# Self-attention of a decoder layer: projections in steps 0, 2, 3 and 4, residuals first, high parts on ScalarE, negated minima, and the end of the rotation on VectorE

## The chip, the cores and the metric

The kernel runs on one core of one Trainium2 chip. The metric is the time on the device in microseconds (us). The engines are PE (TensorE; PEld is its weight load), DVE (VectorE), ACT (ScalarE), POOL (GpSimd) and SP (SyncE, which here only issues transfers).

## The reference

One decoder layer is computed for `x` of shape (4, 1024, 256): self-attention with a residual and a row normalisation, a cross-attention on 77 context rows with a residual and a normalisation, and a feed-forward part with fake quantisation. Only the self-attention is touched:

```
q = (x @ wq.T + bq).reshape(B, S, 16, 64).transpose(0, 2, 1, 3)   # k and v alike
q, k = rope(q, k)               # x * cos + rotate(x) * sin, pairs (even, odd) along the 64
scores = einsum('bhqd,bhkd->bhqk', q, k);  scores = where(causal, -inf, scores)
attn = softmax(scores / sqrt(64));  out = einsum('bhqk,bhkd->bhqd', attn, v)
return out.reshape(B, S, 1024) @ wo.T + bo
```

## The kernel before, in words

`attention` works through 16 **groups** (4 batches of 4 groups); a group i is 4 heads of one batch. A group is two **pairs** of heads: pair n = 2i (called even, p = 0) and pair n = 2i + 1 (odd, p = 1). A pair takes 6 **steps** m = 0..5 (`STEPS`). In each step PE computes two units of score blocks for pair n (`scores`, L464), subtracts each query's maximum with a small matmul (`shift`, L472), and multiplies the two units of the step before with the values (`weigh`, L488). ACT takes the exponentials (`exponentials`, L596), POOL zeroes the corner of the blocks on the diagonal (`mask_probs`, L867) and adds the exponentials up by columns (`add_probs`, L885 and L888). `weigh` of a diagonal unit waits for POOL's mask.

Beside this main work, other work is spread over the same steps:

- **Maxima of the next pair.** PE computes its scores once more in 9 chunks (`max_chunk`, L431), ACT copies each to bfloat16 (`copy_chunk`, L570; three buffers, so copy k waits for the reduction of chunk k - 3), and DVE adds the causal mask in 5 of them (L734) and reduces all (L740, L745). `negate` (L751, L754) then makes the negated row of maxima, and `max_row` (L443) on PE, at the end of step 5, waits for it. The next pair's scores are shifted with that row, copied by ACT (`copy_row`, L561).
- **Projections of the next group.** In the even pair four units of q and k (`project_qk`, L374 to L378) in steps 0, 1, 4 and 5; ACT copies each to `staged` (L578, two buffers), DVE rotates it with four instructions (`rotate`, L675 and L679), and POOL ends the rotation with two more (`turn`, L904 and L905). In the odd pair the output projection of the group before (`project_out`, L415) in steps 0 and 1, which DVE adds to `y` (`residual`, L782, and L776 for the bias in the first group of a batch), and the values (`project_v`, L399 to L401) in steps 4 and 5.
- **Precision.** Weights and x are split in a high part (`split`, L685, a cast to fp32r) and a low part (L687), both on DVE; raw pieces are loaded by SP in three buffers (`load_piece`, L281), in the order of `split_order`.
- **Sums.** `sums` (L500) in step 1, copied by ACT (`spread_sums`, L610), which then issues two transfers (L615); DVE inverts (`invert`, L759), SP stores and broadcasts them (`spread_inverses`, L295 and L299), DVE multiplies (`normalise`, L767). `row_statistics` and `normalise_rows` (L789, L799) are DVE's work on the batch before, in odd pairs.

What sets the order: every engine runs its instructions in the order written. PSUM has three slots of two banks, and `slot_order` lists all uses of them (score units, chunks, projections, sums, the row); use k waits for the reader of use k - 3 (`wait_slot`). So a late copy on ACT, or a late `residual` on DVE, stops PE. `FULL_AT` and `CHUNKS_AT` place projections and chunks in steps.

Of the kernel before, what the change touches and what calls it, by code (L numbers as in the profile page):

```python
# [11 lines left out]
ALU = mybir.AluOpType  # L12
ACT = mybir.ActivationFunctionType
# [22 lines left out]
CHUNKS_AT = [range(0, 0), range(0, 2), range(2, 4), range(4, 6), range(6, 9), range(0, 0)]  # L36
LAST_CHUNKS = max(m for m in range(STEPS) if len(CHUNKS_AT[m]))
# [36 lines left out]

def slot_order():
# [3 lines left out]
    for n in range(PAIRS):  # L79
        i, p = divmod(n, 2)  # L80
        for m in range(STEPS):
            chunks = [("max", n + 1, c) for c in CHUNKS_AT[m]] if n + 1 < PAIRS else []
            order += [("s", n, 2 * m), ("s", n, 2 * m + 1)]
            if m != CHUNKS_LAST:
                order += chunks
            if FULL_AT[p][m]:
                kind, u = FULL_AT[p][m]
                if kind == "out" and i:
                    order.append(("out", i - 1, u))
                if kind != "out" and i + 1 < GROUPS:  # L90
                    order.append((kind, i + 1, u))
            if m == 1 and n:
                order.append(("den", n - 1, 0))
            if m == CHUNKS_LAST:
                order += chunks
            if m == STEPS - 1 and n + 1 < PAIRS:
                order.append(("row", n + 1, 0))
# [4 lines left out]
def split_order():  # L102

    order = [("x", 0, piece) for piece in range(X_PIECES)] + [("qk", 1, kt) for kt in range(KT)]
    for i in range(GROUPS):
        if i + 2 < GROUPS:
            order += [("qk", i + 2, kt) for kt in range(KT)]
        if i + 1 < GROUPS:
            order.append(("v", i + 1, 0))
# [5 lines left out]
def attention(nc, dram, y, psum):  # L115

    ctx = ExitStack()
    with ctx:
# [30 lines left out]
        maxes = sb("maxes", [P, 2, TT + TT // 2])  # L149
        maxa, maxb = maxes[:, :, 0:TT], maxes[:, :, TT:]  # L150
# [52 lines left out]
        s_mcomb = sem("max_combined")  # L203
# [64 lines left out]
        def _(sp):  # L268
# [51 lines left out]
            for i in range(GROUPS):  # L320
# [4 lines left out]
                if i % NG == 3 and i // NG + 1 < B:  # L325
                    load_piece("x", i // NG + 1, X_PIECES - 1)
                if i == 0:
                    sp.dma_start(wo[:, :, :], dram["wo"][0]).then_inc(s_wo, 16)
                else:
                    spread_inverses(n - 1)  # L330
                if i + 2 < GROUPS:
                    for kt in range(KT):
                        load_piece("qk", i + 2, kt)
                if i + 1 < GROUPS:
                    load_piece("v", i + 1, 0)
# [2076 lines left out]
```

## Time and profile before

| | |
|---|---|
| median of 3 runs | 2283.23 us (2282.40 to 2283.68) |
| the profiled execution: its time, its span | 2283.46 us, 2281.6 us |
| PE, share of the span | 82% |
| DVE | 74% |
| POOL | 61% |
| ACT | 56% |

The time of an execution holds about 2 us around the span. Self-attention takes about the first 1415 us of it. Times in the profile are microseconds from the start of the span. In a row of the timeline the columns are start, duration, engine, line, operation, output and inputs with partitions x elements, and the number of instructions merged; behind it, in brackets, the idle time of the engine before it and what ended that idle time ("issue" stands for a wait that the profile puts down to nothing).

### The profile page before, as it was taken

The numbers are of one execution on the slowest core, as the hardware profiler recorded it, in microseconds if no ns is written. First come the engines' busy times: TensorE is split into PE (matmuls) and PEld (weight loads), VectorE is DVE, ScalarE is ACT, GpSimd is POOL, SyncE is SP. The second block draws the span as 40 slices with busy tenths as digits, with TensorE's granted clock in tenths as the row PEclk, the third lists the DMA queues.
The fourth block names the chain that finished last, engine by engine and source line by source line (L and its number), as shares of the span: only waits on it lengthen the run. The fifth ranks groups of instructions, "written<-read, shape, count | busy, mean of one in ns | idle before, by whom it ended". The sixth has DMA issues, their size and how long they took to land. (4 is left out here: it accounts for less than half of the span.)

```text
span 2281.6 us, 42244 instructions
## 1 busy us (share of the span) xinstructions
PE 1881.6 (82%) x16902; PEld 1121.2 (49%) x16907; DVE 1679.5 (74%) x2309; ACT 1276.4 (56%) x1657; POOL 1398.6 (61%) x1066
## 2 busy tenths in 40 slices
PE   6899899898898998898988987578888788884566
PEld 3345445445444544444544543456666566663332
DVE  6777886877877768768768753558768868678676
ACT  3464564464464565555545653076865756874375
POOL 2776776776766767757767766226553653555247
PEclk8999999999999999999999999789898888897796
DMA  6122122122122212221221120200000000100002
GB/s 207 41 51 52 48 70 52 47 52 52 47 52 58 50 38 63 51 55 47 52 52 47 43 52 24 63 2 7 3 2 7 2 2 2 43 3 1 2 1 74
DMA packets 57506, 92.32 MB, mean 40 GB/s; under 512 B 25312, under 2 KB 35552, under 8 KB 53344
## 3 DMA queue, kind: packets, MB, share of 16 engines
q1 hardware_dynamic: 48096, 89.36, 15.6%
q8 instruction: 134, 2.20, 0.4%
q10 hardware_dynamic: 9216, 0.27, 0.2%
q14 instruction: 60, 0.49, 0.1%
HBM read 51.33 MB, written 4.46 MB: 24 GB/s over the span
## 5 line engine op out<-in xcount | busy, mean ns | idle before, releaser
L888 POOL TENSOR_TENSOR acc<-acc,probs 128x1024 f32<-128x1024 f32 (+3 forms) x320 | 578.3, 1807 | 42.1 <-ACT probs L596 13.6
L464 PE MATMUL psum<-operands 64*128 64x512 f32 (+3 forms) x1536 | 318.2, 519 | 54.9 <-ACT chunks L570 34.6
L596 ACT ACTIVATE probs<-psum 128x1024 f32<-128x1024 f32 (+3 forms) x384 | 291.2, 813 | 108.6 <-PE psum L472 108.6
L488 PE MATMUL psum<-probs,vals 128*64 128x512 f32 (+3 forms) x1536 | 305.0, 519 | 42.7 <-issue 38.1
L570 ACT ACTIVATE chunks<-psum 128x1024 bf16<-128x1024 f32 x288 | 278.2, 1025 | 91.2 <-PE psum L431 46.8
L1446 ACT ACTIVATE onehot<-psum 128x1024 bf16<-128x1024 f32 x320 | 323.0, 1038 | 1.4 <-PE psum L1256 1.4
L1274 PE MATMUL psum<-pieces,onehot 128*128 128x64 bf16 x7680 | 292.2, 200 | 25.3 <-ACT vs L1453 18.8
L1853 POOL TENSOR_TENSOR vs<-vs,wgt 128x1280 f32<-128x1280 f32 x64 | 156.3, 2442 | 250.0 <-DVE wgt L1697 249.9
L1274 PEld LDWEIGHTS psum<-pieces,onehot 128*128 128x128 bf16 x7680 | 263.7, 102 | 88.8 <-issue 46.1
L675 DVE SCALAR_TENSOR_TENSOR turned<-staged,bqk,rot 128x512 f32<-128x512 f32 x128 | 156.5, 1262 | 184.4 <-ACT staged L578 178.0
L740 DVE TENSOR_REDUCE maxes<-chunks 128x2 f32<-128x1024 bf16 (+1 forms) x224 | 262.7, 1216 | 14.5 <-ACT chunks L570 4.2
L734 DVE TENSOR_TENSOR chunks<-chunks,later 128x512 bf16<-128x512 bf16 (+1 forms) x160 | 169.3, 1058 | 105.5 <-ACT chunks L570 105.5
L464 PEld LDWEIGHTS psum<-operands 64*128 64x128 f32 x1536 | 127.0, 185 | 190.0 <-ACT chunks L570 106.8
L867 POOL TENSOR_SCALAR_AFFINE_SELECT probs<-probs 128x256 f32<-128x256 f32 x256 | 131.0, 528 | 129.9 <-ACT probs L596 129.8
L1663 DVE TENSOR_TENSOR prod<-psum,xq 128x320 f32<-128x320 f32 x256 | 123.9, 489 | 110.6 <-PE psum L1274 105.5
L1256 PE MATMUL psum<-i0T,near 32*128 32x512 bf16 x640 | 132.3, 414 | 80.0 <-ACT onehot L1446 73.6
L1453 ACT ACTIVATE vs<-psum 128x320 f32<-128x320 f32 x256 | 115.0, 449 | 148.8 <-DVE prod L1663 148.2
L488 PEld LDWEIGHTS psum<-probs,vals 128*64 128x64 f32 x1536 | 97.1, 140 | 194.6 <-issue 183.9
L885 POOL COPY acc<-probs 128x1024 f32<-128x1024 f32 x64 | 68.3, 1068 | 200.1 <-ACT probs L596 200.1
L578 ACT ACTIVATE staged<-psum 128x1024 f32<-128x1024 f32 x64 | 65.6, 1025 | 179.8 <-PE psum L378 158.9
L415 PE MATMUL psum<-wo,ctxT 128*128 128x256 f32 x512 | 127.9, 406 | 27.4 <-DVE y L782 15.9
L904 POOL TENSOR_TENSOR turned<-turned,staged 128x512 f32<-128x512 f32 x64 | 100.9, 1577 | 68.5 <-DVE staged L679 68.5
(228 smaller groups left out, 3443.9 us busy)
## 6 DMA issues: line engine op xcount, KB each, us to landing
operands<-turned SPq DMA_DIRECT2D x124, 256.0 KB, 4.2
rden<-inverse_rows SPq DMA_DIRECT2D x64, 256.0 KB, 3.9
raw<-in_wqk SPq DMA_DIRECT2D x30, 256.0 KB, 4.6
y<-in_x SPq DMA_DIRECT2D x1, 4096.0 KB, 19.3
wo<-in_wo SPq DMA_DIRECT2D x16, 256.0 KB, 2.6
out<-res SPq DMA_DIRECT2D x16, 256.0 KB, 2.1
raw<-in_wv SPq DMA_DIRECT2D x15, 256.0 KB, 4.9
raw<-in_xT SPq DMA_DIRECT2D x12, 256.0 KB, 4.7
```

Source lines behind the costliest of these rows:

```text
L464: nc.tensor.matmul(dst[:, hh, 0:width], ops[n % 2][rows, 1, kt * P:(kt + 1) * P].bitcast(F32), ops[n % 2][rows, 0, a:a + width].bitcast(F3 ...
L488: last = nc.tensor.matmul(obank[rows, hf, a - hf * BANK:BANK], vals[i % 2][:, kt, 2 * p + hh, :], probs[u % PBUF][:, hh, 0:width], start=k ...
L570: nc.scalar.activation(chunks[k % MBUF][:, :, :], slot("max", n, c)[:, :, :], ACT.Copy).then_inc(s_mcopy, 1)
L596: nc.scalar.activation(probs[u % PBUF][:, :, 0:width], slot("s", n, u)[:, :, 0:width], ACT.Exp, scale=1.0 / D ** 0.5).then_inc(s_exp, 1)
L675: V.scalar_tensor_tensor(out=dst, in0=x, scalar=b, in1=table[:, tok], op0=ALU.add, op1=ALU.mult)\
L734: V.tensor_tensor(block, block, mask, ALU.add).then_inc(s_mmask, 1)
L740: V.reduce_max(maxes[:, :, place_of[0]:place_of[-1] + 1:step], src[:, :, 0:len(parts) * width].rearrange("p h (k q) -> p h k q", q=width), ...
L888: G.tensor_tensor(dst, dst, src, ALU.add).then_inc(s_acc, 1)
L1256: last = nc.tensor.matmul(bc[m % 2][:, hf * BANK:(hf + 1) * BANK], near[row:row + Q, NK * j + k, :], i0T[row:row + Q, hp // 2, :], start=T ...
L1274: last = nc.tensor.matmul(out, onehot[:, n % 2, k, tok:tok + P], pieces[b % 2][p][:, h, :, :].rearrange("p (s c) d -> p s (c d)", s=2), st ...
L1446: A.activation(onehot[:, n % 2, k, :], bc[m % 2], ACT.Relu).then_inc(s_oh, 1)
L1853: G.tensor_tensor(v, v, w.broadcast_to([P, TT * NK * 2, HD]), ALU.mult).then_inc(s_wm, 1)
```

## The change

Lists of steps; c0 to c8 are the chunks:

| | before | after |
|---|---|---|
| even pair, steps 0..5, projections | qk0, qk1, -, -, qk2, qk3 | qk0, -, qk1, qk2, qk3, - |
| even pair, chunks | -, 2, 2, 2, 3, - | -, 3, 2, 2, 2, - |
| odd pair, projections | out0, out1, -, -, v0, v1 | out0, out1, v0, -, v1, - |
| odd pair, chunks | -, 2, 2, 2, 3, - | -, -, 3, 3, 3, - |

`step_uses` now gives the order in a step to all engines: chunks and then the projection, except in step 1 (projection, chunks but the last, sums, last chunk) and in step 2 of odd pairs (projection first). `sums` stays in step 1.

- The two instructions of `turn` go from POOL into `rotate` on DVE (8 a group).
- The cast of each split goes from DVE to ACT (`high_x`, `high_qk`, `high_v`); DVE keeps the subtraction (`low`). The pieces of v are loaded before those of q and k. For a new batch ACT casts two pieces of x in step 3 of an odd pair, and two after its last step; SP now issues the load of the fourth piece behind the other three.
- ACT copies the chunks with a scale of -1, DVE takes minima, and `negate` is one instruction instead of two.
- DVE: `residual` comes first in steps 0 and 1 of the odd pair, ahead of the splits and the statistics; the bias is added in steps 4 and 5 of the first group's odd pair (`add_bias`). `rotate` comes behind the maxima of its step, and in step 4 behind `negate` and `normalise`.
- In the prologue the low parts of q and k for group 1, which were made in pair 0, are made before the first maxima, behind ACT's casts.

```diff
-CHUNKS_AT = [range(0, 0), range(0, 2), range(2, 4), range(4, 6), range(6, 9), range(0, 0)]
+CHUNKS_AT = [[range(0, 0), range(0, 3), range(3, 5), range(5, 7), range(7, 9), range(0, 0)],
+             [range(0, 0), range(0, 0), range(0, 3), range(3, 6), range(6, 9), range(0, 0)]]
-FULL_AT = [[("qk", 0), ("qk", 1), None, None, ("qk", 2), ("qk", 3)],
-           [("out", 0), ("out", 1), None, None, ("v", 0), ("v", 1)]]
-CHUNKS_LAST = 1
+FULL_AT = [[("qk", 0), None, ("qk", 1), ("qk", 2), ("qk", 3), None],
+           [("out", 0), ("out", 1), ("v", 0), None, ("v", 1), None]]
...
+def step_uses(n, m):
+
+    full = full_at(n, m)
+    chunks = [("max", n + 1, c) for c in CHUNKS_AT[n % 2][m]] if n + 1 < PAIRS else []
+    if m == 1:
+        sums = [("den", n - 1, 0)] if n else []
+        return ([full] if full else []) + chunks[:-1] + sums + chunks[-1:]
+    if m == 2 and n % 2:
+        return ([full] if full else []) + chunks
+    return chunks + ([full] if full else [])
...
+                if i + 1 < GROUPS:
+                    load_piece("v", i + 1, 0)
                 if i + 2 < GROUPS:
                     for kt in range(KT):
                         load_piece("qk", i + 2, kt)
-                if i + 1 < GROUPS:
-                    load_piece("v", i + 1, 0)
...
                 spread_inverses(n)
                 if i % NG == 2 and i // NG + 1 < B:
-                    for piece in range(X_PIECES - 1):
+                    for piece in range(X_PIECES):
                         load_piece("x", i // NG + 1, piece)
...
-                nc.scalar.activation(chunks[k % MBUF][:, :, :], slot("max", n, c)[:, :, :], ACT.Copy).then_inc(s_mcopy, 1)
+                nc.scalar.activation(chunks[k % MBUF][:, :, :], slot("max", n, c)[:, :, :], ACT.Copy, scale=-1.0)\
+                  .then_inc(s_mcopy, 1)
+
+            def high_x(b, piece):
+
+                hf, kt = divmod(piece, KT)
+                k = pieces["x", b, piece]
+                if b:
+                    act.wait_ge(s_raw[(k - X_PIECES) % RAW], 16 * ((k - X_PIECES) // RAW + 1))
+                    act.wait_ge(s_qk_done, QK_UNITS * NG * b)
+                    act.wait_ge(s_v_done, V_UNITS * (NG * b - 1) + hf + 1)
+                    src = raw[(k - X_PIECES) % RAW][:, :]
+                else:
+                    act.wait_ge(s_first[hf], 16)
+                    src = xT[:, kt, HALVES[hf]]
+                nc.scalar.activation(xT_hi[:, kt, HALVES[hf]], src, ACT.Copy).then_inc(s_high, 1)
...
+            for piece in range(X_PIECES):
+                high_x(0, piece)
+            for kt in range(KT):
+                high_qk(1, kt)
             for c in range(NCH):
                 copy_chunk(0, c)
...
+                    if p == 1 and m == 0 and i + 1 < GROUPS:
+                        high_v(i + 1)
+                    if p == 1 and m == 1 and i + 2 < GROUPS:
+                        for kt in range(KT):
+                            high_qk(i + 2, kt)
...
                     if m == 3:
                         copy_out(n, 0)
+                    if new_x and m == 3:
+                        for piece in range(KT):
+                            high_x(i // NG + 1, piece)
+                if n + 1 < PAIRS:
+                    copy_row(n + 1)
+                if new_x:
+                    for piece in range(KT, X_PIECES):
+                        high_x(i // NG + 1, piece)
...
+                dve.wait_ge(s_term, TERMS * m + 4)
+                V.tensor_tensor(tu[:, 0, :], tu[:, 0, :], od, ALU.subtract).then_inc(s_rot, 1)
+                V.tensor_tensor(tu[:, 1, :], tu[:, 1, :], ev, ALU.add).then_inc(s_rot, 1)
+
+            def low(src, hi, lo, k):
                 dve.wait_ge(s_high, k + 1)
                 V.tensor_tensor(lo, src, hi.bitcast(F32), ALU.subtract).then_inc(s_split, 1)
...
-                V.tensor_tensor(maxa[:, :, TT // 2:TT], maxa[:, :, TT // 2:TT], maxb[:, :, :], ALU.max).then_inc(s_mcomb, 1)
-                dve.wait_ge(s_mcomb, n + 1)
                 dve.wait_ge(s_row, n)
-                V.tensor_scalar(negz[:, :, :, 0], maxa[:, :, :], -1.0, None, ALU.mult).then_inc(s_neg, 1)
+                V.tensor_tensor(negz[:, :, :, 0], lows[:, :, 0:TT], lows[:, :, TT:], ALU.min).then_inc(s_neg, 1)
...
                 for m in range(STEPS):
...
+                    for kind, k, u in step_uses(n, m):
+                        if kind == "max":
+                            maximum(k, u)
+                        elif kind == "out":
+                            residual(k, u)
+                    if m == 2 and n:
+                        invert(n - 1)
+                    if m == LAST_CHUNKS:
+                        if n + 1 < PAIRS:
+                            negate(n + 1)
+                        if n:
+                            normalise(n - 1)
+                    if full_at(n, m) and full_at(n, m)[0] == "qk":
+                        rotate(i + 1, full_at(n, m)[2])
+                    if p == 1 and m == 0 and i + 1 < GROUPS:
+                        low_v(i + 1)
...
-            def turn(i, u):
-
-                m = QK_UNITS * i + u
-                hf, qk = divmod(u, 2)
-                tu = turned[:, :, qk, hf * BANK:(hf + 1) * BANK]
-                pool.wait_ge(s_term, TERMS * (m + 1))
-                G.tensor_tensor(tu[:, 0, :], tu[:, 0, :], staged[m % 2][:, 1, :], ALU.subtract).then_inc(s_rot, 1)
-                G.tensor_tensor(tu[:, 1, :], tu[:, 1, :], staged[m % 2][:, 0, :], ALU.add).then_inc(s_rot, 1)
```

## Rows read from the trace of the kernel before

**Rows 1.** The page's first part: busy us, share of the span, instructions.
```profile
PE 1881.6 (82%) x16902; PEld 1121.2 (49%) x16907; DVE 1679.5 (74%) x2309; ACT 1276.4 (56%) x1657; POOL 1398.6 (61%) x1066
```
**Rows 2.** Timeline of ACT: the first, third and 31st of 32 row copies.
```profile
54.58 1.02 ACT L561 ACTIVATE bias<-psum 128x1024 bf16<-128x1024 f32 x1 [5.62 <-PE psum L443]
...
136.38 1.02 ACT L561 ACTIVATE bias<-psum 128x1024 bf16<-128x1024 f32 x1
...
1352.26 1.02 ACT L561 ACTIVATE bias<-psum 128x1024 bf16<-128x1024 f32 x1
```
**Rows 3.** Busy time by stretch: stretch, length, engines, granted clock, DMA share, GB/s.
```profile
477.26:517.27 40.01, 37.36 (x221) 19.26 (x217) 29.36 (x31) 24.43 (x30) 29.75 (x24) 1.00 0.15 38
...
517.27:563.96 46.69, 40.80 (x253) 22.80 (x249) 37.94 (x52) 22.45 (x28) 32.69 (x26) 0.96 0.28 60
...
261.55:305.71 44.16, 39.06 (x252) 22.32 (x249) 36.99 (x38) 22.45 (x28) 30.95 (x24) 1.00 0.34 81
```
**Rows 4.** Timeline of PE, pairs 10 and 11: three of the waits.
```profile
494.11 1.13 PE L464 MATMUL psum<-operands 64*128 64x512 f32 x4 [1.16 <-ACT chunks L570]
...
527.36 3.14 PE L488 MATMUL psum<-probs,vals 128*64 128x512 f32 x8 [2.46 <-issue]
531.55 3.72 PE L415 MATMUL psum<-wo,ctxT 128*128 128x256 f32 x16 [1.06 <-DVE y L782]
```
**Rows 5.** Timeline of POOL at the start of pair 11.
```profile
525.00 1.71 POOL L905 TENSOR_TENSOR turned<-turned,staged 128x512 f32<-128x512 f32 x1
526.66 1.40 POOL L867 TENSOR_SCALAR_AFFINE_SELECT probs<-probs 128x256 f32<-128x256 f32 x2
```
**Rows 6.** Timeline of DVE: a first rotation's start, then DVE work with POOL idle.
```profile
484.29 1.56 DVE L675 SCALAR_TENSOR_TENSOR turned<-staged,bqk,rot 128x512 f32<-128x512 f32 x2 [11.23 <-ACT staged L578]
...
668.45 0.69 DVE L687 TENSOR_TENSOR xT_low<-raw,xT_high 128x512 fp32r<-128x512 f32 x1
669.06 1.41 DVE L675 SCALAR_TENSOR_TENSOR turned<-staged,bqk,rot 128x512 f32<-128x512 f32 x2
...
670.50 1.42 DVE L679 SCALAR_TENSOR_TENSOR staged<-staged,bqk,rot 128x512 f32<-128x512 f32 x2
```
**Rows 7.** Timeline of POOL and DVE, pair 10: the two engines at once.
```profile
488.92 1.28 POOL L904 TENSOR_TENSOR turned<-turned,staged 128x512 f32<-128x512 f32 x1
490.16 1.72 POOL L905 TENSOR_TENSOR turned<-turned,staged 128x512 f32<-128x512 f32 x1
497.76 2.35 POOL L888 TENSOR_TENSOR acc<-acc,probs 128x1024 f32<-128x1024 f32 x1
...
489.92 2.50 DVE L675 SCALAR_TENSOR_TENSOR turned<-staged,bqk,rot 128x512 f32<-128x512 f32 x2 [1.56 <-ACT staged L578]
...
498.38 2.02 DVE L734 TENSOR_TENSOR chunks<-chunks,later 128x512 bf16<-128x512 bf16 x1 [1.03 <-ACT chunks L570]
...
641.83 5.72 DVE L740 TENSOR_REDUCE maxes<-chunks 128x2 f32<-128x1024 bf16 x5
```
**Rows 8.** Busy time by stretch of 4 us in pair 1.
```profile
99.00:103.00 4.00, 0.49 (x10) 0.26 (x6) 3.93 (x6) 1.53 (x4) 2.40 (x2) 1.00 0.00 0
103.00:107.00 4.00, 2.70 (x8) 1.12 (x10) 3.66 (x4) 0.00 (x0) 3.85 (x5) 0.57 0.64 127
```
**Rows 9.** Pair 13: inversion, a copy of ACT, the load of x; the page's landing time.
```profile
640.58 0.24 DVE L759 RECIPROCAL rcol<-dcol 128x16 f32<-128x16 f32 x1
...
639.93 0.60 ACT L604 ACTIVATE osum<-psum 128x512 f32<-128x512 f32 x1
...
643.60 1.52 SPq L281 DMA_DIRECT2D raw<-in_xT  x3
...
raw<-in_xT SPq DMA_DIRECT2D x12, 256.0 KB, 4.7
```
**Rows 10.** Prologue: SP's first raw loads, DVE's first mask of a chunk.
```profile
37.56 1.08 SPq L281 DMA_DIRECT2D raw<-in_wqk  x2
...
38.65 0.42 DVE L734 TENSOR_TENSOR chunks<-chunks,later 128x512 bf16<-128x512 bf16 x1
```

More of the change, by code:

```diff
@@ L72, with full_at @@
 MASKED = [c for c in range(NCH) if causal_corners(c)]
+def full_at(n, m):
+    i, p = divmod(n, 2)
+    if not FULL_AT[p][m]:
+        return None
+    kind, u = FULL_AT[p][m]
+    if kind == "out":
+        return (kind, i - 1, u) if i else None
+    return (kind, i + 1, u) if i + 1 < GROUPS else None
+def step_uses(n, m):
[7 more added lines that the diff above has]
+    return chunks + ([full] if full else [])
 def slot_order():
@@ L79, in slot_order @@
     for n in range(PAIRS):
-        i, p = divmod(n, 2)
         for m in range(STEPS):
[L82 to L97, printed above, removed]
+            order += [("s", n, 2 * m), ("s", n, 2 * m + 1)] + step_uses(n, m)
+        if n + 1 < PAIRS:
+            order.append(("row", n + 1, 0))
     order.append(("den", PAIRS - 1, 0))
@@ L626, in _ @@
                 i, p = divmod(n, 2)
+                new_x = p == 1 and i % NG == 2 and i // NG + 1 < B
                 for m in range(STEPS):
@@ L805, in _ @@
             for piece in range(X_PIECES):
-                split_x(0, piece)
+                low_x(0, piece)
+            for kt in range(KT):
+                low_qk(1, kt)
             dve.wait_ge(s_const, 16 * 3)
-            dve.wait_ge(s_set, 6)
+            dve.wait_ge(s_set, 7)
             spread_value_bias()
@@ L815, in _ @@
                 i, p = divmod(n, 2)
+                new_x = p == 1 and i % NG == 2 and i // NG + 1 < B
                 for m in range(STEPS):
[L817 to L824 removed]
@@ L853, in _ @@
+                if new_x:
+                    for piece in range(KT, X_PIECES):
+                        low_x(i // NG + 1, piece)
             invert(PAIRS - 1)
@@ L915, in _ @@
             pool.wait_ge(s_set, 6)
-            for u in range(QK_UNITS):
-                turn(0, u)
+            G.memset(lows[:, :, :], 1e38).then_inc(s_set, 1)
             for n in range(PAIRS):
@@ L920, in _ @@
                 for m in range(STEPS):
-                    if p == 1 and m == 0 and i + 1 < GROUPS:
-                        turn(i + 1, QK_UNITS - 1)
                     for u in (2 * m, 2 * m + 1):
@@ L2350, in lay_attention @@
     o["ident"] = np.eye(128).astype(bf)
-    o["later"] = np.where(i[None, :] > i[:, None], -1e30, 0).astype(bf)
+    o["later"] = np.where(i[None, :] > i[:, None], 1e30, 0).astype(bf)
     o["rot"] = rope_tables()
```

168 lines of the change are left out of this document (66 added, 102 removed).

## The prediction, made before the changed kernel was built or run

> **What bounds the kernel now.** The page's first part has PE at 82% of the span, DVE at 74% [rows 1], too close to decide by shares, so I read the attention pair by pair. The 32 row copies of ACT mark the pairs: 14 groups, pairs 2 to 29, take 1352.26 - 136.38 = 1215.9 us, 86.85 a group [rows 2]. An even pair takes 40.0, which leaves some 46.8 for the odd one in the mean; pair 11 (46.7) is such a pair, and pair 5 (44.2) a lean one at full clock [rows 3]. PE's waits in the timeline say why. In an even pair PE is idle for 40.0 - 37.4 = 2.6 us [rows 3], all of it waits for slots, when short chunk matmuls outrun ACT's copies (1.16 the longest) [rows 4]; odd pairs have the same. Odd pairs alone wait 2.46 us and more in step 1 for POOL's masks, since POOL first ends a late rotation [rows 4, 5], and in pair 11 another 1.06 for the residual, which stands on DVE behind splits and statistics [rows 4]. In the odd pair all of this is what the change attacks.
>
> **Odd pair.** `turn` is gone from POOL, residuals come first. From lean pair 5, 44.2, which waits for masks too but for no residual, I take 2.46 for the masks, and 0.7 for slots: by laying out the new order of uses with these rows' durations I find waits of 0.4, 0.5, 0.4 and 0.6 (third chunk behind the copied values, then two units and v1 behind chunk copies) instead of 2.6 in sum. So 41.0, against 46.8. The statistics, the low parts and the normalised rows now lie between the second residual at 14 and the first maximum at 23, where DVE has some 7 us free; if that cover goes, it is a wait like the residual's 1.06 now. The casts are 3 x 0.60 on ACT [rows 9], which is 22 of 47 us busy [rows 3]; nothing.
>
> **Even pair.** Here the change puts work where there was room before. What DVE must now finish ahead of the row of maxima is three rotations of six instructions (before: two of four), all maxima, and `negate`. Counted from the pair's first score:
> - The first rotation starts at 484.29 - 477.26 = 7.0 [rows 3, 6].
> - Free of POOL, a rotation costs 2 x 1.41 + 2 x 0.69 = 4.2 [rows 6]; three cost 12.6. Nine chunks cost 12.8: 1.14 a reduction (5.72 for five) [rows 7] and some 0.5 for each of five masks [rows 10]. The inversion and `negate` take 0.5 [rows 9]. Sum 32.9.
> - Not free: a mask started at 498.38 beside POOL's sum of 497.76 took 2.02 instead of 0.42, ending just behind it, and two rotation instructions beside two of `turn` took 2.50 instead of 1.41, one of theirs for one of POOL's; five reductions beside POOL took no longer [rows 7, 10]. So each of POOL's sums (2.35 for 1024 columns) that meets a rotation is paid in full.
> - Laying POOL's list beside this: rotation 0 meets masks and sums of units 2 and 3, +1.7; chunks meet units 4 and 5, +1.5; rotation 1 (from 22.7) meets units 6 and 7, whose exponentials end at 23 and 24, +3.8; rotation 2 (from 33.0) meets units 8 to 11, +3.2. Sum 10.2.
>
> `negate` ends at 43.1, and with the row's matmuls, 0.6, the pair takes 43.7. PE alone would need 40.0 less 1.3 of slot waits, 38.7; so a wait of 5 us for DVE is new, and comes 14 times. How POOL and DVE share is the term that decides: with no meeting the pair is 38.7; with every handover at the full length of both instructions my layout ends at 47. I take 43.7, since the handover is visible: L905, 1.28 when free, took 1.72, so it waited 0.44 of DVE's 0.71 [rows 7].
>
> The Trainium skill ("SBUF — State Buffer", Who interferes with whom) says that a VectorE instruction with two SBUF inputs contends with a GpSimd instruction that reads SBUF, that the loser fully blocks, and that `tensor_reduce` does not contend. Taken literally, full blocking gives the 47; the trace agrees on who contends and shows a shorter handover. This rule speaks against moving `turn` to DVE.
>
> **Clock.** After PE stood nearly idle for 4 us in pair 1 (busy 0.49 of 4), the granted clock was 0.57 over the next 4 us, near the lower of its levels of 1.2 and 2.4 GHz for most of it [rows 8], 4 x 0.43 = 1.7 us lost. Pair 11 shows 0.96 over 47 us, pair 5 with one short wait 1.00 [rows 3]. The 5 us wait above should bring this at the start of each odd pair: I take 1.3, between 0 and 1.7.
>
> **New batch** (3 odd pairs). SP issues the loads of x only behind the inversion: 3.0 us behind it in pair 13, landing 4.7 later [rows 9]. The inversion now comes behind three maxima, at about 28.3 of the pair, so x lands at 36; ACT comes to its casts at 31.5 and waits 4.5, with the exponentials of step 4 queued behind them, and PE behind those for a slot. With the casts 5 a pair, 15 in all; nothing if the loads were early, 20 if the pair's clock drops too.
>
> **Prologue.** ACT's casts of q and k for group 1 stand ahead of its chunk copies and wait for raw pieces issued at 37.56 before [rows 10]. The rotations end earlier without POOL's part, so by my layout the pieces are issued near 34.5 and land near 40; the first mask, at 38.65 [rows 10], comes near 43. About +4 (0 to 6, as far as DVE's start can slip with the loads). Minima for maxima: nothing. `negate` becomes one instruction, already in the chain. SP passes v ahead of q and k: all land at about 31, used from 44 on. Group 0 (81.8 [rows 2]) saves about 2: 44.6 and 35.
>
> **Sum.** 14 x (43.7 + 1.3 + 41.0 - 86.85) = -11.9; +15; +4; -2: +5. On the profiled execution's 2283.46 this is 2289; the median 2283.23 is 0.2 lower, which changes nothing. A difference of 0.2% (4.6 us) is about what a measurement can tell from none.
>
> **Rivals.**
> 1. *The sums miss the rotations* (faster). If one handover falls out of each of rotations 1 and 2 (-3.5), `negate` ends at 39.6, PE waits about 1 us, the clock holds: 14 x (40.2 + 41.0 - 86.85) + 17 = -62, so 2221. It decides from a chain under about 41. For it: POOL is rid of 12 us a group. Against: units 6 and 7 come exactly when rotation 1 starts.
> 2. *Handovers at full length* (slower): 14 x 3.3 = 46 more, 2335. For it: masks that waited 1.6 us in full; against: L905's 0.44.
> 3. *The clock holds* through the waits: -18, so 2271. Pair 5 kept 1.00 over its 2.46 [rows 3]; against it, a longer wait did lower it in pair 1 [rows 8].
> 4. *The loads of x are in time*: -15, so 2274, if SP is quicker than in pair 13.
> 5. *The odd pair doesn't gain*: it stays at pair 5's 44.2, because a wait for a slot takes the place of the masks: +44, 2333.
>
> **How the numbers follow.** The forecast (2289, by itself 2270 to 2310) gets 0.40, of it 0.26 slower, 0.12 the same, 0.02 faster. Rival 1: 0.15, faster. Rival 2: 0.14, slower. Rival 3: 0.17, of it 0.13 faster, 0.03 the same, 0.01 slower. Rival 4: 0.06, of it 0.04 faster, 0.02 the same. Rival 5: 0.08, slower. So faster 0.34, the same 0.17, slower 0.49. One us in the chain of an even pair is 14 us of the sum, so the range is wide: 2248 leaves out the farther half of rival 1, 2322 the farther part of rivals 2 and 5.
>
> **What would show it.** Right: even pairs of 43 to 44.5 us, with a wait of some 5 us ahead of the row's matmuls that `negate` ends, DVE busy nearly without a gap from 7 to 43; odd pairs near 41 to 42.5 with no wait for masks or residuals, and a clock under 1.00 at their start; three odd pairs 5 us longer, with ACT idle until x lands; pair 0 starting near 58. Wrong: even pairs under 41 (the meetings), or odd pairs over 44 (the slots).

## The result, and the profile after

The changed kernel takes 2298.24 us (median of 4 runs, 2295.82 to 2306.01) against 2283.45 us for the kernel before on the same chips: ratio 1.0065, 95% interval 1.0044 to 1.0087. It is slower, by 15 us. The profiled execution took 2297.02 us, its span 2295.1.

The first part of the page of the changed kernel, to set beside [rows 1]:

```profile
PE 1883.4 (82%) x16907; PEld 1129.6 (49%) x16907; DVE 1621.8 (71%) x2344; ACT 1311.0 (57%) x1718; POOL 1204.9 (52%) x939
```

POOL lost 194 us of work, and DVE, which took it over, shows less busy time than before, because the casts went to ACT and its masks meet POOL less often. DVE, POOL and PE look no busier and the kernel is slower: the loss is in two waits, PE's for `negate` at the end of every even pair, with a slower clock behind it, and ACT's for a load in three odd pairs. ACT's row copies mark the pairs, as in [rows 2] (timeline of ACT, changed kernel; first, third, 11th to 13th, 31st and 32nd copy):

```profile
54.02 1.02 ACT L561 ACTIVATE bias<-psum 128x1024 bf16<-128x1024 f32 x1 [4.97 <-PE psum L448]
...
133.56 1.02 ACT L561 ACTIVATE bias<-psum 128x1024 bf16<-128x1024 f32 x1 [1.28 <-PE psum L448]
...
489.29 1.02 ACT L561 ACTIVATE bias<-psum 128x1024 bf16<-128x1024 f32 x1 [1.28 <-PE psum L448]
533.93 1.02 ACT L561 ACTIVATE bias<-psum 128x1024 bf16<-128x1024 f32 x1 [8.04 <-PE psum L448]
575.88 1.02 ACT L561 ACTIVATE bias<-psum 128x1024 bf16<-128x1024 f32 x1 [1.28 <-PE psum L448]
...
1373.46 1.02 ACT L561 ACTIVATE bias<-psum 128x1024 bf16<-128x1024 f32 x1 [1.28 <-PE psum L448]
1402.21 1.02 ACT L561 ACTIVATE bias<-psum 128x1024 bf16<-128x1024 f32 x1 [2.21 <-PE psum L448]
```

Pair 10 takes 533.93 - 489.29 = 44.6 us (40.0 before), pair 11 takes 42.0 (46.7 before). All fourteen such even pairs take 44.6; eleven of the odd ones 41.9 to 43.1, and three, pairs 5, 13 and 21, 49.1 to 49.7.

DVE and PE at the end of pair 10 (timeline, changed kernel: rotations 1 and 2 on DVE with the reductions after them, then PE's last product and its next instruction):

```profile
511.45 3.45 DVE L716 SCALAR_TENSOR_TENSOR turned<-staged,bqk,rot 128x512 f32<-128x512 f32 x2
...
514.94 3.42 DVE L720 SCALAR_TENSOR_TENSOR staged<-staged,bqk,rot 128x512 f32<-128x512 f32 x2
...
518.40 0.69 DVE L723 TENSOR_TENSOR turned<-turned,staged 128x512 f32<-128x512 f32 x1
...
521.86 3.88 DVE L716 SCALAR_TENSOR_TENSOR turned<-staged,bqk,rot 128x512 f32<-128x512 f32 x2
...
525.78 1.67 DVE L720 SCALAR_TENSOR_TENSOR staged<-staged,bqk,rot 128x512 f32<-128x512 f32 x2
527.48 1.63 DVE L723 TENSOR_TENSOR turned<-turned,staged 128x512 f32<-128x512 f32 x1
529.04 1.21 DVE L724 TENSOR_TENSOR turned<-turned,staged 128x512 f32<-128x512 f32 x1
530.17 2.33 DVE L776 TENSOR_REDUCE lows<-chunks 128x2 f32<-128x1024 bf16 x2
532.54 0.23 DVE L788 TENSOR_TENSOR negmax<-lows 128x16 bf16<-128x16 f32 x1
...
524.97 1.72 PE L493 MATMUL psum<-probs,vals 128*64 128x512 f32 x8
532.82 1.06 PE L448 MATMUL psum<-ident,negmax 128*64 128x128 bf16 x16 [6.13 <-DVE negmax L788]
```

PE has done its work at 526.7 and waits 6.13 us for `negate`, which stands behind both rotations. A rotation takes 8.2 and 8.3 us here against 4.2 with POOL idle [rows 6]. What it meets is in POOL's timeline (changed kernel; two sums beside reductions of DVE in pair 9, two beside rotation 1, two beside rotation 2), and in two instructions of rotation 1:

```profile
481.70 2.38 POOL L922 TENSOR_TENSOR acc<-acc,probs 128x1024 f32<-128x1024 f32 x1
484.22 1.85 POOL L922 TENSOR_TENSOR acc<-acc,probs 128x768 f32<-128x768 f32 x1
...
511.88 2.47 POOL L922 TENSOR_TENSOR acc<-acc,probs 128x1024 f32<-128x1024 f32 x1 [3.62 <-ACT probs L626]
514.50 2.65 POOL L922 TENSOR_TENSOR acc<-acc,probs 128x1024 f32<-128x1024 f32 x1
...
523.11 2.09 POOL L922 TENSOR_TENSOR acc<-acc,probs 128x768 f32<-128x768 f32 x1
526.88 1.69 POOL L922 TENSOR_TENSOR acc<-acc,probs 128x512 f32<-128x512 f32 x1
...
512.03 2.87 DVE L716 SCALAR_TENSOR_TENSOR turned<-staged,bqk,rot 128x512 f32<-128x512 f32 x1
514.94 2.76 DVE L720 SCALAR_TENSOR_TENSOR staged<-staged,bqk,rot 128x512 f32<-128x512 f32 x1
```

(A merged row gives the shape of its first instruction only, so the sums are shown one at a time.) A sum of 1024 columns takes 2.38 us beside reductions and 2.47 and 2.65 beside rotation 1, so it loses 0.1 and 0.3 us. The rotation is 4.0 us longer beside the two: an instruction of some 0.75 us takes 2.87 behind the first sum and 2.76 behind the second. The two engines take turns, and the sums are the longer turn. Beside rotation 2 the smaller sums lose 0.2 and 0.4 us (1.85 and 1.27 when free).

The granted clock falls in that wait and stays low into the next pair (changed kernel, busy time by stretch, columns as in [rows 3]):

```profile
526.00:530.00 4.00, 0.69 (x6) 0.02 (x2) 3.96 (x4) 0.00 (x0) 3.55 (x4) 0.92 0.00 0
530.00:534.00 4.00, 1.18 (x18) 1.01 (x20) 3.97 (x6) 0.07 (x1) 0.00 (x0) 0.50 0.00 0
534.00:538.00 4.00, 4.00 (x21) 1.81 (x22) 3.88 (x6) 1.94 (x3) 0.00 (x0) 0.72 0.00 0
```

0.50 is the lower of the two levels, 1.2 GHz. Pair 13 shows the third loss, the load of x (ACT and SP, changed kernel; [rows 9] has the same place before):

```profile
653.22 0.62 ACT L634 ACTIVATE osum<-psum 128x512 f32<-128x512 f32 x1
658.62 1.27 ACT L585 ACTIVATE xT_high<-raw 128x512 fp32r<-128x512 f32 x2 [4.78 <-DMA raw<-in_xT]
659.80 1.71 ACT L626 ACTIVATE probs<-psum 128x1024 f32<-128x1024 f32 x2
...
653.47 6.97 SPq L288 DMA_DIRECT2D raw<-in_xT  x4
```

ACT stands 4.78 us for x (3.93 in pair 5, 3.79 in pair 21), and the exponentials of step 4 stand behind it.

**Where the time went**, all from the row copies:

| term | forecast, us | measured, us |
|---|---|---|
| 14 groups | -11.9 | 14 x (44.64 + 42.41 - 86.85) = +2.8 |
| three pairs of a new batch | +15 | 3 x (49.46 - 42.41) = +21.2 |
| prologue | +4 | 54.02 - 54.58 = -0.6 |
| group 0 | -2 | 79.5 - 81.8 = -2.3 |
| pair 30, lighter than the others | none | 28.8 - 30.1 = -1.3 |
| to the last row copy | +5 | 1402.21 - 1382.31 = +19.9 |

The profiled execution is 13.6 us longer, not 19.9: from the last row copy to the end, almost all of it code that the change does not touch, it took 892.9 instead of 899.3 us. Over all the profiles of this study that stretch took 888 to 903 us, in no order with the edits; small effects are therefore read from pair lengths and not from totals. The even pairs of the changed kernel repeat to 0.01 us. Odd pairs behind a fall of the clock do not: pair 19, where the two kernels have the same code, takes 41.9 us in the changed kernel and 42.9 with x loaded early, and the mean of the eleven differs by 0.15.

### The profile page after: what moved, and what is told of

Read it like the earlier page. It is cut to its first block and busy times, and to the rows that moved or that the text cites. A ratio compares the mean times of both kernels' runs of the same rounds, so it can differ in the third digit from the quotient of the medians.

```text
span 2295.1 us, 42278 instructions
## 1 busy us (share of the span) xinstructions
PE 1883.4 (82%) x16907; PEld 1129.6 (49%) x16907; DVE 1621.8 (71%) x2344; ACT 1311.0 (57%) x1718; POOL 1204.9 (52%) x939
## 5 line engine op out<-in xcount | busy, mean ns | idle before, releaser
L922 POOL TENSOR_TENSOR acc<-acc,probs 128x1024 f32<-128x1024 f32 (+3 forms) x320 | 585.2, 1829 | 154.3 <-ACT probs L626 125.7
L469 PE MATMUL psum<-operands 64*128 64x512 f32 (+3 forms) x1536 | 323.8, 542 | 19.0 <-ACT chunks L570 18.6
L1294 PE MATMUL psum<-pieces,onehot 128*128 128x64 bf16 x7680 | 286.5, 198 | 26.5 <-ACT vs L1473 19.8
L1294 PEld LDWEIGHTS psum<-pieces,onehot 128*128 128x128 bf16 x7680 | 258.1, 101 | 87.9 <-issue 44.6
L493 PE MATMUL psum<-probs,vals 128*64 128x512 f32 (+3 forms) x1536 | 292.5, 502 | 4.6 <-POOL probs L901 4.6
L776 DVE TENSOR_REDUCE lows<-chunks 128x2 f32<-128x1024 bf16 (+1 forms) x224 | 265.5, 1216 | 21.6 <-ACT chunks L570 11.7
L469 PEld LDWEIGHTS psum<-operands 64*128 64x128 f32 x1536 | 135.5, 196 | 156.7 <-issue 87.5
L770 DVE TENSOR_TENSOR chunks<-chunks,later 128x512 bf16<-128x512 bf16 (+1 forms) x160 | 96.5, 603 | 126.0 <-ACT chunks L570 126.0
L436 PE MATMUL psum<-operands 64*128 64x512 f32 (+3 forms) x768 | 119.0, 399 | 34.1 <-ACT probs L626 17.9
L720 DVE SCALAR_TENSOR_TENSOR staged<-staged,bqk,rot 128x512 f32<-128x512 f32 x128 | 138.0, 1118 | 2.3
L811 DVE TENSOR_TENSOR y<-y,psum 128x1024 f32<-128x1024 f32 x32 | 39.1, 1222 | 137.6 <-issue 110.9
```

The costliest lines, as they stand in the source:

```text
L469: nc.tensor.matmul(dst[:, hh, 0:width], ops[n % 2][rows, 1, kt * P:(kt + 1) * P].bitcast(F32), ops[n % 2][rows, 0, a:a + width].bitcast(F3 ...
L493: last = nc.tensor.matmul(obank[rows, hf, a - hf * BANK:BANK], vals[i % 2][:, kt, 2 * p + hh, :], probs[u % PBUF][:, hh, 0:width], start=k ...
L720: V.scalar_tensor_tensor(out=x, in0=x, scalar=b, in1=table[:, tok], op0=ALU.add, op1=ALU.mult)\
L776: V.tensor_reduce(lows[:, :, place_of[0]:place_of[-1] + 1:step], src[:, :, 0:len(parts) * width].rearrange("p h (k q) -> p h k q", q=width ...
L922: G.tensor_tensor(dst, dst, src, ALU.add).then_inc(s_acc, 1)
L1294: last = nc.tensor.matmul(out, onehot[:, n % 2, k, tok:tok + P], pieces[b % 2][p][:, h, :, :].rearrange("p (s c) d -> p s (c d)", s=2), st ...
```

## The experiments

All but one (the rotation's end on DVE, alone) start from the changed kernel; "both mends" are the rotation's end on POOL and x loaded early. Their pair lengths (mean of the even pairs 2 to 28; mean or range of the odd pairs 3 to 29 without 5, 13 and 21, which are the "new batch"):

| kernel | time, us | ratio to before, 95% | even | odd, most | new batch |
|---|---|---|---|---|---|
| before | 2283 to 2289 | 1 | 40.2 | 44 to 51 | 44.2 to 49.6 |
| changed | 2298.2 | 1.0065, 1.0044 to 1.0087 | 44.6 | 42.4 | 49.5 |
| third rotation late | 2280.3 | 0.9974, 0.9958 to 0.9991 | 37.9 | 47.5 to 49.0 | 53.0 to 55.1 |
| x loaded early | 2285.5 | 1.0011, 0.9990 to 1.0032 | 44.6 | 42.6 | 43.4 to 44.6 |
| rotation's end on POOL | 2239.3 | 0.9793, 0.9774 to 0.9811 | 40.4 | 42.2 | 48.6 to 49.1 |
| sums not read (one run) | 2178.4 | - | 37.9 | 40.8 | 47.4 to 47.9 |
| fill of 11 | 2318.9 | 1.0136, 1.0089 to 1.0182 | 47.3 | 40.8 | 47.4 to 47.7 |
| fill of 6 | 2275.0 | 0.9953, 0.9934 to 0.9971 | 44.2 | 40.8 | 46.5 to 48.4 |
| before, rotation's end on DVE | 2321.0 | 1.0149, 1.0111 to 1.0186 | 40.3 | 47 to 52 | 48.7 to 50.2 |
| both mends | 2222.0 | 0.9723, 0.9688 to 0.9758 | 40.4 | 42.3 | 43.8 to 44.0 |
| ... and third rotation late | 2196.4 | 0.9607, 0.9578 to 0.9636 | 37.9 | 42.2 to 44.7 | 43.8 to 44.3 |
| both mends, casts on DVE | 2228.4 | 0.9756, 0.9721 to 0.9791 | 40.6 | 42.2 | 44.9 to 45.3 |
| both mends, residual last | 2227.9 | 0.9749, 0.9728 to 0.9770 | 40.4 | 42.6 | 43.9 to 44.6 |
| both mends, old steps | 2330.9 | 1.0199, 1.0177 to 1.0222 | 40.5 | 47 to 53 | 47.9 to 55.3 |

### The end of the rotation back on POOL

```diff
-                dve.wait_ge(s_term, TERMS * m + 4)
-                V.tensor_tensor(tu[:, 0, :], tu[:, 0, :], od, ALU.subtract).then_inc(s_rot, 1)
-                V.tensor_tensor(tu[:, 1, :], tu[:, 1, :], ev, ALU.add).then_inc(s_rot, 1)
...
+                    if p == 0 and m and full_at(n, m - 1):
+                        turn(*full_at(n, m - 1)[1:])
```

> The last two instructions of each rotation go back to POOL, all else as changed. Theory: DVE's chain ahead of negate loses 3 x 1.4 = 4.2 us, the even pair falls to about 40.5; the odd pair gets back a wait for POOL's masks of 1.5 to 3 us. 15 x (-4.1 + 2.3) = -27, about 2271 us. Rival (POOL's two instructions meet DVE's rotations as its sums do, so nothing is won in the even pair): even pairs 43 to 45 and odd pairs 44 to 46, about 2330.

Even pairs fell by 4.2 us, as the theory had it, odd pairs stayed at 42.2, better than it had it, and the kernel is 2.1% faster than before. PE, in this kernel:

```profile
512.47 0.64 PE L448 MATMUL psum<-ident,negmax 128*64 128x128 bf16 x16 [2.28 <-DVE negmax L785]
515.58 0.65 PE L493 MATMUL psum<-probs,vals 128*64 128x256 f32 x4 [0.39 <-POOL probs L898]
516.39 0.44 PE L493 MATMUL psum<-probs,vals 128*64 128x128 f32 x4 [0.16 <-POOL probs L898]
```

The wait for `negate` is 2.28 us instead of 6.13, and POOL's masks cost 0.55, not the 2.46 of before [rows 4]: the fourth rotation is one step earlier than it was, so POOL has done its end before the odd pair's masks. The move of `turn` is the part of the change that harms most; everything else in it together is a gain of 2%, in spite of the late load of x. The negated minima and the new order in the prologue were not undone by themselves.

The clock, too, fell less here. Behind the wait of 2.28 us the granted clock over the first 8 us of the odd pair was 0.79 to 0.86 in eight of the fourteen pairs and 1.00 in the other six, and a group with the fall is only 0.1 to 0.3 us longer than one without.

### The third rotation behind `negate`

```diff
+                    if m == LAST_CHUNKS and full_at(n, 3) and full_at(n, 3)[0] == "qk":
+                        rotate(i + 1, full_at(n, 3)[2])
-                    if full_at(n, m) and full_at(n, m)[0] == "qk":
+                    if m != 3 and full_at(n, m) and full_at(n, m)[0] == "qk":
```

> In the changed kernel even pairs take 44.64 us, and PE stands 6.13 us before the row of maxima; odd pairs take 42 to 43. Only the third rotation moves on DVE, from step 3 to behind negate and normalise in step 4. Theory (DVE's chain ahead of negate bounds the even pair): negate comes 7.5 us earlier, the even pair falls to PE's own 38.9; the odd pair pays some 1.5 to 3 us, because the residual comes behind two late rotations, and gets back up to 1.3 if the clock holds. 15 x (-5.7 + 1.5) = -63, about 2235 us. Rival (slots or ACT bound the even pair, and the wait shown for negate is only where it surfaces): even pairs stay over 43, time within 10 us of 2298.

Half right. Even pairs fell to 37.9, so DVE's chain was what bound them, and slots and ACT did not. But odd pairs rose by 5.5 us in the mean where I had allowed 1.5 to 3 (DVE, then PE, of this kernel, around pair 9):

```profile
440.62 3.74 DVE L716 SCALAR_TENSOR_TENSOR turned<-staged,bqk,rot 128x512 f32<-128x512 f32 x2
...
448.70 1.21 DVE L811 TENSOR_TENSOR y<-y,psum 128x1024 f32<-128x1024 f32 x1
...
449.96 5.99 PE L420 MATMUL psum<-wo,ctxT 128*128 128x256 f32 x16 [5.07 <-DVE y L811]
```

The residual comes only when both late rotations are done, now beside the sums of the odd pair, and PE waits 5.07 us for its slot. The clock falls with it: the 16 matmuls of the output projection take 5.99 us here, 3.72 at full clock [rows 4]. With six instructions a rotation, moving one only moves the wait: of 94 us gained in even pairs (14 x 6.75) 18 are left in the total.

### Sums that write but do not read

```diff
+                if n % 2 == 0:
+                    if kt:
+                        pool.wait_ge(s_acc, k)
+                    G.memset(dst, 1.0).then_inc(s_acc, 1)
```

> In even pairs POOL's column sums and copies are replaced by fills of the same elements, which write but read nothing; the sums of exponentials of even pairs are left out of the computation. Theory (each sum that meets a two-input instruction of DVE is paid in full): DVE's rotations of units 1 and 2 take about 4.3 us instead of 7.6, negate ends before PE needs it, even pairs 38.9, so 15 x -5.7 = -86, about 2212 us. Rival 1 (DVE's own instructions are the length of the chain, whatever POOL does): even pairs stay over 43. Rival 2 (any work of POOL blocks, reading or writing): rotations that meet a fill stay long, even pairs 41 to 44.

Even pairs fell to 37.9. Rotation 1 of this kernel (timeline of DVE, then POOL):

```profile
465.42 1.32 DVE L716 SCALAR_TENSOR_TENSOR turned<-staged,bqk,rot 128x512 f32<-128x512 f32 x2
466.77 1.41 DVE L720 SCALAR_TENSOR_TENSOR staged<-staged,bqk,rot 128x512 f32<-128x512 f32 x2
468.22 0.69 DVE L723 TENSOR_TENSOR turned<-turned,staged 128x512 f32<-128x512 f32 x1
468.83 0.69 DVE L724 TENSOR_TENSOR turned<-turned,staged 128x512 f32<-128x512 f32 x1
...
467.46 2.02 POOL L921 MEMSET acc<- 128x1024 f32 x2 [5.17 <-ACT probs L626]
```

Two fills run from 467.46 to 469.48 beside the last three instructions of the rotation, and no instruction of it is longer than when free. Nor is a fill: 0.95 us each, with 0.12 between them, as where DVE does nothing with two inputs. So DVE's own work is not the length of the chain, and POOL's activity as such does not block: what blocks is that both read. The fills are also shorter than the sums, so this run alone could not say how much is from that; the overlap without loss is what rules out rival 2. This is the rule of the Trainium skill ("SBUF — State Buffer", Who interferes with whom), that two SBUF inputs on VectorE contend with a GpSimd instruction that reads SBUF and not with one that only writes; the trace agrees. The run also gives the floor of odd pairs, 40.8. It came out 34 us below what was expected, because the wait at the end of the even pair is gone and with it the fall of the clock in the odd pairs.

### Matmuls in the wait: what the clock costs

```diff
+                wait_slot(pe, "row", n, 0)
+                dst = slot("row", n, 0)
+                if n % 2 and 1 < n < PAIRS - 1:
+                    for k in range(11):
+                        nc.tensor.matmul(dst[HEADS[0], 0, :], ones[:, :], rot[:, 0, 0:BANK], start=True, stop=True)
                 pe.wait_ge(s_neg, n + 1)
```

> The changed kernel, but in the wait at the end of each even pair from 2 to 28 PE runs 11 matmuls on constants into the slot of the row, which the row then overwrites (about 0.45 us each, 5 of the 6.13 us it waits). Theory of the clock (the wait lets the granted clock fall, and the odd pair pays): even pairs stay at 44.6, the granted clock of the first 8 us of odd pairs rises from 0.5 to 0.7 to 1.00, odd pairs fall from 42.0 to 43.1 to the 40.8 seen where PE never waited; 14 x -1.6 = -22 us, about 2275. Rival (odd pairs are longer for DVE's fourth rotation and the late residual, not for the clock): odd pairs stay at 42 to 43 and the time at 2298.

A matmul of this kind is two records of 0.43 us, so 11 take 9.4 us, more than the wait, and even pairs rose to 47.3. All the same, odd pairs fell to 40.8. The rival for that is that DVE had more time, so the run was repeated with 6.

> As the fill run, which overshot: a pair of its matmuls took 0.85 us instead of 0.45, even pairs rose to 47.3, while odd pairs fell to 40.8 at a clock of 1.00. Now 6 instead of 11, 5.1 us, less than the wait. Theory of the clock: even pairs back at 44.6, odd pairs at 40.8, 14 x -1.7 = -24 us against the changed kernel, some 2276 to 2285. Rival (odd pairs fell because the longer even pair gave DVE time to finish the fourth rotation before the odd one): odd pairs back at 42 to 43, no gain.

The fill of 6, PE at the end of an even pair (timeline), then the first 8 us of the odd pair 11 (busy time by stretch):

```profile
524.00 0.64 PE L451 MATMUL psum<-ident,negmax 128*64 128x128 bf16 x16 [1.00 <-DVE negmax L791]
...
524.20:532.20 8.00, 8.00 (x66) 5.50 (x62) 6.12 (x8) 3.78 (x6) 4.07 (x4) 1.00 0.24 49
```

The same stretch of pair 11 in the changed kernel:

```profile
533.47:541.47 8.00, 8.00 (x44) 5.00 (x40) 4.41 (x7) 3.75 (x5) 2.92 (x4) 0.83 0.33 65
```

The clock is 1.00 where it was 0.83, and the row's matmuls take 0.64 us, in the changed kernel 1.06. Even pairs are 44.2, those 0.4 less; behind the fill PE still waits 1.00 us for DVE, in each of them, so DVE had no more time than before, and odd pairs are at 40.8. The theory of the clock holds: 42.4 - 40.8 = 1.6 us an odd pair are paid for PE having stood still, on top of the wait itself. In the two profiles, pairs 2 to 29 together are 30 us shorter with the fill, 6 of them in even pairs; by the medians, matmuls whose result is thrown away make the changed kernel 23 us faster, 2275 against 2298.

### The loads of x ahead of the inverses

```diff
+                if i % NG == 2 and i // NG + 1 < B:
+                    for piece in range(X_PIECES - 1):
+                        load_piece("x", i // NG + 1, piece)
                 spread_inverses(n)
```

> Only SP's order changes: three pieces of x for the next batch are loaded ahead of the inverses. Theory (ACT waits for a late load of x in three odd pairs): pairs 5, 13 and 21, now 49.1 to 49.7 us, fall to about 43.5 (42.3 and two casts), so -18 us in all, 2280. Rival (the wait is for the casts and the low parts themselves, or for the values' projection): these pairs stay over 48, and the time stays at 2298.

The three pairs fell from 49.5 to 43.6, 44.6 and 43.4, 16.8 us in sum, near the 18 of the theory; the total is 12.7 lower. The wait for x was what held them.

### Both mends, and a version that beats both kernels

> The two measured mends together: the rotation's last two instructions on POOL again (which gave even pairs of 40.4 and 2239 us), and the loads of x ahead of the inverses (which took pairs 5, 13 and 21 from 49.5 to 43.9). Theory (the two waits are on different pairs and add up): 2239 - 3 x 5.4 = 2223 us, even pairs 40.4, odd pairs 42.3, the three of a new batch near 43.9. Rival (in those three pairs the rotation's end on POOL delays what the early load gives): the three stay at 46 or more, 2232.

The two add up: 2222 us, 2.8% under the kernel before. The last step takes the third rotation behind `negate` again, now with four instructions on DVE, and orders POOL's ends by hand:

```diff
+TURN_AT = [(0, 0, (0, 1)), (1, 2, (0, 3)), (2, 3, (0, 5)), (3, 4, (1, 0))]
...
+                    for q, k, at in TURN_AT:
+                        if (p, m) == at and full_at(n - p, k):
+                            turn(*full_at(n - p, k)[1:])
```

> As the run before it, with the third rotation on DVE behind negate and normalise, its end on POOL in step 5, and the end of the fourth rotation on POOL behind the masks and sums of step 0 of the odd pair. Theory: negate comes about 5 us earlier, even pairs fall to the 37.9 that PE needs alone; without six instructions a rotation DVE reaches the first residual near 9 of the odd pair, about when PE asks for it, so odd pairs stay at 41.5 to 42.5. 15 x -2.5 = -38 against the run before, about 2186 us. Rival (the residual comes late, as when the third rotation was moved with all its six instructions on DVE: odd pairs of 48): odd pairs of 44 and more, 2210 or slower.

Even pairs reach 37.9. Of the eleven odd pairs seven lie within the 41.5 to 42.5 expected, two take 43.0, and pairs 11 and 27 take 44.7 and 44.6. The kernel takes 2196 us (expected 2186), ratio 0.9607, the fastest correct kernel of the study. In pair 11 PE waits 1.32 us in step 1 and 1.22 for the operands of the next pair, whose transfer now starts later:

```profile
505.64 1.72 PE L496 MATMUL psum<-probs,vals 128*64 128x512 f32 x8 [1.32 <-ACT probs L629]
...
520.32 1.02 PE L439 MATMUL psum<-operands 64*128 64x128 f32 x10 [1.22 <-DMA operands<-turned]
```

### The rotation's end on DVE, alone, in the kernel before

Made in the kernel before, at the end of `rotate`; nothing else of the change:

```diff
+                dve.wait_ge(s_term, TERMS * m + 4)
+                V.tensor_tensor(tu[:, 0, :], tu[:, 0, :], od, ALU.subtract).then_inc(s_rot, 1)
+                V.tensor_tensor(tu[:, 1, :], tu[:, 1, :], ev, ALU.add).then_inc(s_rot, 1)
...
-                    if p == 1 and m == 0 and i + 1 < GROUPS:
-                        turn(i + 1, QK_UNITS - 1)
...
-                    if p == 0 and m and FULL_AT[0][m - 1] and i + 1 < GROUPS:
-                        turn(i + 1, FULL_AT[0][m - 1][1])
```

> The kernel before with one part of the change alone: turn is done by DVE behind each rotation. Theory (the place of turn is the harm, but how large depends on the order around it): in the old order only two rotations stand ahead of negate, so even pairs stay at 40 to 41; in odd pairs the wait for POOL's masks (2.46 us) goes, but DVE comes about 3 us later to the residuals, behind rotations, splits and statistics: odd pairs 46 to 49. Together 0 to +30, about 2300 us. Rival (turn on DVE is good where it is not ahead of negate): odd pairs fall to 44, 2250 us.

2321 us, 1.5% slower, beyond what the theory said (odd pairs 47 to 52). Even pairs hardly move (40.3; pair 14 alone takes 42.6), since only two rotations stand ahead of `negate` in that order. In odd pairs the residual is late (PE, this kernel):

```profile
453.79 6.04 PE L415 MATMUL psum<-wo,ctxT 128*128 128x256 f32 x16 [4.34 <-DVE y L785]
...
545.99 6.03 PE L415 MATMUL psum<-wo,ctxT 128*128 128x256 f32 x16 [6.91 <-DVE y L785]
```

So the move is harmful in both orders, in each at the place where DVE is late.

### The other parts, each undone on top of both mends

Casts of the high parts back on DVE, ahead of each low part (ACT's calls of `high_x`, `high_qk` and `high_v` go):

```diff
+                if k >= X_PIECES:
+                    dve.wait_ge(s_raw[(k - X_PIECES) % RAW], 16 * ((k - X_PIECES) // RAW + 1))
+                V.tensor_copy(hi, src).then_inc(s_high, 1)
                 dve.wait_ge(s_high, k + 1)
                 V.tensor_tensor(lo, src, hi.bitcast(F32), ALU.subtract).then_inc(s_split, 1)
```

> Base: the changed kernel with the rotation's end on POOL and x loaded early (2222 us). The casts of the high parts go back from ACT to DVE, next to the low parts. Theory (DVE has some 7 us free behind the residuals in odd pairs, where the casts land): even pairs 40.4, odd pairs 42.3 within 0.5, time within 8 us of 2222. Rival (the casts on ACT were a gain of their own, since on DVE each can wait for a sum of POOL): odd pairs 43.5 or more, 2240.

Even and odd pairs don't move by more than 0.2; only the three of a new batch lose 1.3 in the mean, and two even pairs behind a new batch 1.4 and 1.5. That is 6 us over pairs 2 to 29, and the medians differ by 6 as well, with ranges that overlap. The rival is out: on this base, putting the casts on ACT gains 0.3% at most, all of it at a new batch.

The residual behind the low parts and the statistics:

```diff
-                        elif kind == "out":
-                            residual(k, u)
...
+                    if full_at(n, m) and full_at(n, m)[0] == "out":
+                        residual(*full_at(n, m)[1:])
```

> Same base (2222 us). In steps 0 and 1 of odd pairs the residual comes behind the low parts, the statistics and the normalised rows again. Theory (it mattered before only because DVE came late): most odd pairs stay at 42.3, those with statistics or normalised rows rise by up to 2 us, 0 to +12 us in all. Rival (residuals first carry the gain of the odd pairs): all odd pairs rise by 2 us or more, 2250.

Odd pairs rise by 0.3, 5 us in all, at the edge of what totals show, and not far above the 0.15 by which their mean varies. Once DVE isn't late, the residual's place hardly matters.

The old places of projections and chunks (the order within steps 1 and 2 is the old one too, the two early casts of x go to step 5, the fourth `turn` ahead of the masks):

```diff
-CHUNKS_AT = [[range(0, 0), range(0, 3), range(3, 5), range(5, 7), range(7, 9), range(0, 0)],
-             [range(0, 0), range(0, 0), range(0, 3), range(3, 6), range(6, 9), range(0, 0)]]
+CHUNKS_AT = [[range(0, 0), range(0, 2), range(2, 4), range(4, 6), range(6, 9), range(0, 0)]] * 2
...
-FULL_AT = [[("qk", 0), None, ("qk", 1), ("qk", 2), ("qk", 3), None],
-           [("out", 0), ("out", 1), ("v", 0), None, ("v", 1), None]]
+FULL_AT = [[("qk", 0), ("qk", 1), None, None, ("qk", 2), ("qk", 3)],
+           [("out", 0), ("out", 1), None, None, ("v", 0), ("v", 1)]]
```

> Same base (2222 us), with the projections and chunks in the steps they had before (and the two early casts of x in step 5). Theory (the new steps are what saves the slot waits and the late masks): even pairs 40.0, bound by slots again; odd pairs 44 to 45, with the wait of 2.46 us for the masks, since the fourth rotation is again in step 5; 15 x 2 = +30, about 2252 us. Rival (the placing does nothing, the odd pair's gain is from the residuals and the casts): within 10 us of 2222.

I expected 2252, it took 2331, 109 us more than with the new steps. With the order that the change gives DVE, the placing is worth 4.8% of the time, more than the 2.8% by which both mends beat the kernel before. Whether the new steps alone, with DVE's old order, would make the kernel before faster was not tried. PE's wait for the masks is back, and longer than before the change (PE, this kernel, pair 9):

```profile
455.01 2.26 PE L492 MATMUL psum<-probs,vals 128*64 128x512 f32 x8 [3.86 <-issue]
```

A part of it is clear: DVE comes later to the two late rotations. `normalise` now stands ahead of both (`negate` did before too), so POOL is done with the last end of a rotation 10.6 us into the pair, before the change 9.0 (526.71 in [rows 5], pair 11 starting at 517.73), and the clock falls after the wait. Why odd pairs with statistics or new rows reach 51 to 55 us, I did not take apart; for pair 13 the profile shows 2.83 us behind ACT's chunk copies in step 4 as well.

## Why the prediction was right

The forecast was slower, 2289 us in 2248 to 2322; it is 2298, 9 us above. The loss itself, forecast as some 5 us, is 15: a small difference of large terms, so the terms say more than the sum.

- **The odd pair** was to lose the wait for the masks and for the residual: neither is left in pair 11 of the changed kernel, and the four slot waits forecast as 0.4, 0.5, 0.4 and 0.6 are 0.39, 0.41, 0.65 and 0.65. Forecast 41.0 without the clock, shown 40.8 by both fill runs; rival 5, no gain here, is out.
- **The even pair's chain** was to end at 43.1 after the first score, and its length to be 43.7. Measured in pair 10, whose first score starts at 489.18: 532.77 - 489.18 = 43.6, and 44.6. Rotation 1 starts at 22.3 and rotation 2 at 32.7 behind that score, laid out at 22.7 and 33.0; they take 8.2 and 8.3 us, laid out at 8.0 and 7.4. The price of a handover to POOL, taken from L905's 0.44 [rows 7], is 0.1 to 0.4 in the sums here, mostly less than forecast; rotation 2 is longer all the same, so the layout of what it meets was short by 0.9. Of the 0.9 us missing a pair 0.5 are this chain and 0.4 the row's matmuls, which run at the low clock, an effect that I had only put into the odd pair. They are 13 us of the sum, more than the whole error.
- **The handover at full length** (rival 2) would have been 47, and 44.6 lies nearer to the forecast. That both must read was shown by the fills; that a sum loses only 0.1 to 0.4 us to an instruction of some 0.75 is read from POOL's rows. The second sum beside rotation 1 starts at 514.50, when the instruction of DVE that ends at 514.90 is already under way, so it can lose no more than what is left of it. The prediction took 47 for what the Trainium skill says, and read too much into it. The Trainium skill ("SBUF — State Buffer", Summary: rules for kernel authors) has the second one to issue blocked until the first finishes, and the trace agrees with that.
- **The clock** (rival 3 had it hold): forecast 1.3 an odd pair, shown 1.6. Without this term the forecast would have been 2271, a gain.
- **New batch**: forecast 5 a pair, measured 7.1 by the difference to other odd pairs (21.2 / 3), 5.6 by loading early (16.8 / 3). The mechanism, ACT behind a load that SP issues behind the inversion, was right, and rival 4 with it wrong. The wait was not short of the forecast 4.5 (3.93, 4.78 and 3.79 us); what the 5 left out is the fall of the clock behind it, 0.57 from 659 to 667 in pair 13. The prediction had named it, at 20 for the three.
- **Prologue**: the one term with the wrong sign, +4 against -0.6. The step that failed was "land near 40": the pieces were issued at 32.8 and cast at 36.1, 3.3 us later, where I had put the issue at 34.5 and the landing at 40, 5.5 us apart:

```profile
32.76 1.08 SPq L288 DMA_DIRECT2D raw<-in_wqk  x2
...
36.05 1.37 ACT L592 ACTIVATE wqk_high<-raw 128x512 fp32r<-128x512 f32 x2 [3.12 <-DMA raw<-in_wqk]
...
38.73 0.42 DVE L770 TENSOR_TENSOR chunks<-chunks,later 128x512 bf16<-128x512 bf16 x1
```

The first mask came at 38.73, as before [rows 10]. The 4.7 us that loads take in the middle of the kernel [rows 9] were too long a measure for the prologue.

Rival 1, no meetings, is out as well: even pairs under 41 came only with `turn` off DVE, with a rotation moved, or with sums that don't read. That the sum was near is partly luck, because errors cancel: even pairs (13 us) and x (6) came out longer, the prologue (5), pair 30 (1) and the unchanged rest of the kernel (6) shorter.

## What to carry to other kernels

Two instructions that look free on another engine are priced by where they stand: ask which result that others wait for is queued behind them, and whether they read two SBUF operands while GpSimd reads too: each sum of 2.4 us that a rotation met here cost it 2.0 us. The wait of TensorE of 6.1 us cost 1.6 us of slow clock behind it, the wait of 2.3 us at most 0.3, so count the clock behind a long wait as part of its price. One change can hold a gain of 2% and a loss that outweighs it; undo the parts one at a time before judging it.

## What the runs showed that I had not expected

- Matmuls thrown away in a wait paid: with 6 in each, odd pairs fell from 42.4 to 40.8, and even pairs too, from 44.6 to 44.2.
- Two fills of 128x1024 by POOL ran in the middle of a rotation of DVE with neither longer (0.95 us a fill, 0.66 to 0.75 an instruction).
- Code that no edit touched, from the last row copy on, took between 888 and 903 us from one profile to the next, as much as the effect under study, while the even pairs of the changed kernel repeated to 0.01 us.
- In the kernel with the rotation's end on POOL, the same wait of 2.28 us was followed by a fall of the clock in eight pairs of fourteen and by none in six.
